# One stage for both first products: four sweeps over row tiles of the adjacency matrix and its transpose

### Which function is being tuned?

```python
def _message(X, A, W):
    deg = jnp.sum(A, axis=1, keepdims=True)
    A_norm = A / jnp.where(deg > 0, deg, 1.0)
    return A_norm @ X @ W
X_in = _message(X, A, W_in)
X_out = _message(X, A.T, W_out)
...
x = _layernorm(x + X_in + X_out)
x = _layernorm(x + L1(x, adj))     # out_degree-scaled adj @ x, W, relu
x = _layernorm(x + L2(x, adj))     # two Chebyshev convolutions: four products with adj
x = _layernorm(x + L3(x, adj))     # two attention layers masked by adj
```

### What does the change do?

The first stage and pass "in" become one stage of 128 half-row tiles, in four sweeps of 32: adj's first 2048 columns, those of adj.T (a new input `adj_r`, adj transposed outside the kernel), then the other 2048 columns of both. All tiles but nine (`WHOLE`) are split. The loads use the six-slot ring of the passes. ScalarE sums the rows of every tile as it makes the high part, and these sums give the degrees of both products; the column sums on VectorE and the degree matmuls are gone. The first layer's norm is done inside sweep four for chunks 0 to 3 and during the first chunk of pass "l1" for chunks 4 to 7. The normed rows stay in SBUF (in `t1t`), and pass "l1" adds them from there; the GpSimd sum that rebuilt them is gone.

```diff
+    WHOLE = (0, 1, 2, 113, 116, 119, 122, 125, 127)
...
+        Z_AT = {(NT if k < 4 else 3 * NT) + 3 + 2 * (k % 4): k for k in range(NCH)}
+        Z_OUT_AT = {T + 4: k for T, k in Z_AT.items()}
+        W_AT = {2 * NT + 3 + 2 * c: c for c in range(4)}
+        NORM_AT = {105: 0, 109: 1, 115: 2, 119: 3}
...
             load_x(0)
-            for i in range(2 * NO):
-                sweep, n = divmod(i, NO)
-
-                sp.wait_ge(o_pe, i + 1)
-                sp.wait_ge(o_act, OT * (i + 1))
-                sp.wait_ge(o_dve, i + 1)
-                src = adj[n * OT * P:(n + 1) * OT * P, sweep * OC:(sweep + 1) * OC]
-                if i == 0:
-                    for t in range(OT):
-                        sp.dma_start(pair_tile(i, t), src[t * P:(t + 1) * P, :]).then_inc(first_in[t], 16)
-                    load_x(1)
-                else:
-                    sp.dma_start(ring[:, i % FR, :].rearrange("p (t c) -> p t c", t=OT),
-                                 src.rearrange("(t p) c -> p t c", p=P)).then_inc(loaded[i % FR], 16)
-                if i in (3, 4):
-                    load_x(i - 1)
-
             for T in range(TILES):
-                c, g = divmod(T, NG)
-                if T < RAW:
-
-                    done = 2 * NO + T // 2 + 1
-                    sp.wait_ge(o_pe, done)
-                    sp.wait_ge(o_act, OT * done)
-                    sp.wait_ge(o_dve, done)
-                else:
-                    sp.wait_ge(mm_done, T - RAW + 1)
-                sp.dma_start(raw_tile(T), adj_t[c % NCH, g]).then_inc(tile_in[T % RAW], 16)
+                wait_some(sp, mm_done, T - RAW + 1)
+                if T < FT:
+                    sweep, u = divmod(T, NT)
+                    half = slice(sweep // 2 * OC, (sweep // 2 + 1) * OC)
+                    src = (adj, adj_r)[sweep % 2][u * P:(u + 1) * P, half]
+                else:
+                    c, g = divmod(T - LATE, NG)
+                    src = adj_t[c % NCH, g]
+                if T == 0:
+                    for h in range(2):
+                        part = slice(h * OC // 2, (h + 1) * OC // 2)
+                        sp.dma_start(raw_tile(T)[:, part], src[:, part]).then_inc(first_in[h], 16)
+                else:
+                    sp.dma_start(raw_tile(T), src).then_inc(tile_in[T % RAW], 16)
...
+            def messages(T):
+
+                sweep, u = divmod(T, NT)
+                out = [psum[:, 4 * (sweep % 2) + b, :] for b in range(OC // CH)]
+                if sweep == 0 and u in [part.start for part in X_PARTS]:
+                    pe.wait_ge(x0_in[[part.start for part in X_PARTS].index(u)], 16)
+                if u == 0 and sweep == 2:
+                    pe.wait_ge(z_ready, 4)
+                if u == 0 and sweep == 3:
+                    pe.wait_ge(y_used, 4)
+                if T in WHOLE:
+                    tile = raw_tile(T)
+                    if T > 0:
+                        landed(pe, T)
+                    for b in range(OC // CH):
+                        if T == 0 and b % 2 == 0:
+                            pe.wait_ge(first_in[b // 2], 16)
+                        if b == OC // CH - 1:
+
+                            pe.wait_ge(high_made, T + 1)
+                        last = nc.tensor.matmul(out[b], x0[:, u, :], tile[:, b * CH:(b + 1) * CH],
+                                                start=(u == 0), stop=(u == NT - 1))
+                else:
+                    high, low = flat(high_tile(T)), flat(low_tile(T))
+                    if sweep == 0:
+                        pe.wait_ge(x0_low, len([k for k in X_SPLIT if X_SPLIT[k].start <= u]))
+                    pe.wait_ge(high_made, T + 1)
+                    for part in range(2):
+                        for b in range(OC // CH):
+                            nc.tensor.matmul(out[b], xs0[:, part, u, :], high[:, b * CH:(b + 1) * CH],
+                                             start=(u == 0 and part == 0), stop=False)
+                    pe.wait_ge(low_made, lows(T))
+                    for b in range(OC // CH):
+                        last = nc.tensor.matmul(out[b], xs0[:, 0, u, :], low[:, b * CH:(b + 1) * CH],
+                                                start=False, stop=(u == NT - 1))
+                last.then_inc(mm_done, 1)
...
+            def out_rows(k):
+
+                pe.wait_ge(consts, 16 * N_CONSTS)
+                pe.wait_ge(z_copied, k + 1)
+                for t in range(TPC):
+                    last = nc.tensor.matmul(psum[:, k % 4, t * D:(t + 1) * D], stage[k % 4][:, t * P:(t + 1) * P],
+                                            w_out_s[:, :], start=True, stop=True)
+                last.then_inc(z_rows, 1)
+
+            def in_products(c):
+
+                pe.wait_ge(agg_act, c + 1)
+                for t in range(TPC):
+                    last = nc.tensor.matmul(psum[:, 4 + c % 4, t * D:(t + 1) * D], stage[c % 4][:, t * P:(t + 1) * P],
+                                            w_in_s[:, :], start=True, stop=True)
+                last.then_inc(y_ready, 1)
...
+            for T in range(FT):
+                messages(T)
+                if T in Z_AT:
+                    out_rows(Z_AT[T])
+                if T in W_AT:
+                    in_products(W_AT[T])
+                if T - 3 in NORM_AT:
+                    in_columns(NORM_AT[T - 3])
+
+            for T in range(FT, TILES):
+                c, g = divmod(T - LATE, NG)
                 multiply(T)
-                if T == 1:
-                    degrees(1)
-                if T == 3:
-                    out_rows(1)
-                if c >= 1 and g == (1 if kind_of(c - 1) in ELU_KINDS else 0):
+                if c == NCH:
+
+                    if g < 2:
+                        in_products(4 + 2 * g)
+                        in_products(5 + 2 * g)
+                    if 3 <= g < 7:
+                        in_columns(g + 1)
+                    continue
...
             def low(T):
+                if T in WHOLE:
+                    return
...
+            def add_in(c):
+
+                ve.wait_ge(y_ready, c + 1)
+                for t in range(TPC):
+                    node = c * TPC + t
+                    last = nc.vector.scalar_tensor_tensor(
+                        x0[:, node, :], psum[:, 4 + c % 4, t * D:(t + 1) * D], inv_r[:, node:node + 1],
+                        x0[:, node, :], ALU.mult, ALU.add)
+                last.then_inc(y_used, 1)
...
+            def in_norm(c):
+                ve.wait_ge(rstd_ready, c + 1)
+                for t in range(TPC):
+                    last = nc.vector.tensor_scalar(in_ys(c)[:, t, :], x0[:, c * TPC + t, :], mv[:, t, 0:1],
+                                                   rstd[:, t:t + 1], ALU.subtract, ALU.mult)
+                last.then_inc(ys_ready, 1)
...
-                    ve.wait_ge(xr_made, k + 1)
-                    steps.inc(nc.vector.scalar_tensor_tensor(rs[:, :, :], rs[:, :, :], 0.0, xr[:, k % 2],
+                    steps.inc(nc.vector.scalar_tensor_tensor(rs[:, :, :], rs[:, :, :], 0.0, in_ys(k),
                                                              ALU.max, ALU.add))
                     steps.wait()
-                    ve.sem_inc(xr_used, 1)
...
+                if T in (74, 82):
+
+                    c = 0 if T == 74 else 2
+                    out_degrees(slice(c * TPC, (c + 2) * TPC))
+                    add_in(c)
+                if T in (76, 84):
+                    add_in(1 if T == 76 else 3)
+                if T == 97:
+                    out_degrees(slice(4 * TPC, NT))
+                if T == 98:
+                    mixed_degrees()
+                if T in (104, 114, 121):
+                    c = 2 * (104, 114, 121).index(T)
+                    in_degrees(slice(c * TPC, (c + 2) * TPC))
+                if T in NORM_AT:
+                    add_out(NORM_AT[T])
+                    in_moments(NORM_AT[T])
+                if T - 2 in NORM_AT:
+                    in_norm(NORM_AT[T - 2])
+                if T - 5 in NORM_AT:
+                    split_low(NORM_AT[T - 5])
+                if T in (123, 125):
+                    add_out(4 if T == 123 else 5)
+
+            for c in range(NCH, CHUNKS):
+                before = kind_of(c - 1)
                 for g in range(NG):
-                    low(NG * c + g)
-                    if c == 0 and g == 2:
-                        scales(1)
-                    if c == 0 and g == 4:
-                        residuals(1, slice(0, 2))
-                    if c == 0 and g == 5:
-                        residuals(1, slice(2, 4))
-                    if c == 0 and g == 6:
-                        row_scales()
-                    if before is None:
+                    low(NG * c + g + LATE)
+                    if c == NCH:
+
+                        if g == 0:
+                            in_degrees(slice(6 * TPC, NT))
+                            add_out(6)
```

(223 more changed lines are left out.)

167 lines of the change are left out of this document (62 added, 105 removed).

### What did one profiled run look like?

One profiled execution on the slowest core, in us unless ns is written; L12 is line 12 of the kernel. 1 busy time (PEld: TensorE's weight loads), 2 busy tenths in 40 slices (PEclk: granted clock), 3 DMA queues, 4 the chain that ended last, 5 costly groups with the idle time before them and its releaser, 6 DMA issues. The chain is left out here.

```text
span 2403.6 us, 33634 instructions
## 1 busy us (share of the span) xinstructions
PE 2330.3 (97%) x12800; PEld 1958.5 (81%) x12800; DVE 2107.9 (88%) x2720; ACT 1594.7 (66%) x1975; POOL 331.0 (14%) x331
## 2 busy tenths in 40 slices
PE   7999999999999999999999979999999799999997
PEld 3565888877788888888888869999999689999996
DVE  6998899999988888888899988888888689999995
ACT  5655677766677666677777656666666566666664
POOL 1000011245200000000023421111110211111111
PEclk9999999999999999999999989999999899999999
DMA  9877899989999988899999754444444355444440
GB/s 355 330 283 303 303 368 361 365 344 361 360 384 378 363 344 344 329 373 381 376 357 354 272 207 146 146 146 145 145 145 146 106 161 151 151 151 150 150 132 14
DMA packets 109551, 623.75 MB, mean 260 GB/s; under 512 B 12240, under 2 KB 14544, under 8 KB 52048
## 3 DMA queue, kind: packets, MB, share of 16 engines
q1 hardware_dynamic: 104752, 608.22, 69.8%
q0 software_dynamic: 4640, 13.38, 1.6%
HBM read 613.16 MB, written 8.39 MB: 259 GB/s over the span
## 5 line engine op out<-in xcount | busy, mean ns | idle before, releaser
L645 DVE TENSOR_TENSOR low_ring<-raw_ring,high_ring 128x2048 fp32r<-128x2048 f32 x384 | 880.6, 2308 | 104.9 <-ACT high_ring L1124 99.9
L1124 ACT ACTIVATE high_ring<-raw_ring 128x2048 fp32r<-128x2048 f32 x384 | 732.7, 1915 | 261.8 <-PE psum L484 251.5
L479 PE MATMUL psum<-high_ring,xs 128*128 128x512 f32 x1536 | 606.5, 395 | 2.1 <-ACT high_ring L1124 2.1
L480 PE MATMUL psum<-high_ring,xs 128*128 128x512 f32 x1536 | 599.1, 390 | 0.0
L1239 ACT ACTIVATE pt_h<-psum 128x512 fp32r<-128x512 f32 x512 | 296.0, 599 | 282.6 <-PE psum L579 271.9
L949 DVE TENSOR_TENSOR pt_l<-psum,pt_h 128x512 fp32r<-128x512 f32 x512 | 341.2, 686 | 109.4 <-ACT pt_h L1239 103.0
L567 PE MATMUL psum<-pt_h,xs 128*128 128x256 f32 x2048 | 421.7, 289 | 2.3 <-DVE pt_l L949 2.2
L484 PE MATMUL psum<-low_ring,xs 128*128 128x512 f32 x1536 | 411.0, 389 | 1.2 <-DVE low_ring L645 1.2
L567 PEld LDWEIGHTS psum<-pt_h,xs 128*128 128x128 f32 x2048 | 334.3, 190 | 12.4 <-DVE pt_l L949 7.6
L484 PEld LDWEIGHTS psum<-low_ring,xs 128*128 128x128 f32 x1536 | 288.3, 188 | 62.0 <-DVE low_ring L645 2.0
L479 PEld LDWEIGHTS psum<-high_ring,xs 128*128 128x128 f32 x1536 | 289.1, 188 | 60.7 <-issue 2.5
(11 more groups left out here) (157 smaller groups left out, 2038.4 us busy)
## 6 DMA issues: line engine op xcount, KB each, us to landing
raw_ring<-in_adj_t_dram SPq DMA_DIRECT2D x384, 1024.0 KB, 4.9
ring<-in_adj_dram SPq DMA_DIRECT2D x256, 512.0 KB, 3.7
ring<-in_adj_dram SPq DMA_DIRECT2D x31, 2048.0 KB, 8.2
x_d<-tmp_r POOLq DMA_DIRECT2D x16, 256.0 KB, 4.6
ring<-in_adj_dram SPq DMA_DIRECT2D x2, 1024.0 KB, 6.8
xr<-x_d POOLq DMA_DIRECT2D x8, 256.0 KB, 6.8
h_d<-hy POOLq DMA_DIRECT2D x16, 128.0 KB, 2.3
x_s<-x_d POOLq DMA_DIRECT2D x16, 128.0 KB, 4.5
```

Source lines behind the costliest of these rows:

```text
L479: nc.tensor.matmul(o, xs[p % 2][:, 0, u, :], high[:, j, :], start=(u == 0), stop=False)
L480: nc.tensor.matmul(o, xs[p % 2][:, 1, u, :], high[:, j, :], start=False, stop=False)
L645: nc.vector.tensor_tensor(flat(low_tile(T)), raw_tile(T), flat(high_tile(T)).bitcast(fp32), ALU.subtract).then_inc(low_made, 1)
L1124: nc.scalar.activation(flat(high_tile(T)), raw_tile(T), ACT.Copy).then_inc(high_made, 1)
```

### How fast was the old version?

| what | value |
|---|---|
| time, median of 3 | 2406.5 us (2404.44 to 2406.94) |
| profiled execution | 2405.34 us, span 2403.6 us |
| busy in the span | PE 97%, VectorE 88%, ScalarE 66%, GpSimd 14% |
| busy, 300 to 360 us (pass "in") | PE 60.00 of 60, VectorE 57.43, DMA share 0.97, 368 GB/s |
| busy, 180 to 240 us (first stage) | PE 57.69 of 60, VectorE 53.25, DMA share 0.79, 306 GB/s |
| busy, 540 to 600 us (pass "l1") | PE 57.75 of 60, VectorE 59.28, DMA share 0.93, 361 GB/s |
| first matmul of the first stage | starts at 7.13 us |
| first matmul of pass "in" | starts at 235.94 us |
| matmuls with w_in_s (after one tile of the next chunk) | the first starts at 271.1 us, the last of the eighth chunk at 433.9 us |

### What was predicted before the run?

TensorE was taken as the bound: 7 us start, 33 whole tiles, 326 split tiles and 15 small matmuls make 381, about 385 with waits, 45 less; the seam returns 12, net -33, so 2373 us, between 2354 and 2393.

### Faster or slower?

The edit saved 1.4% of the run time.

| | before | after |
|---|---|---|
| time, median | 2406.72 us (2404.44 to 2407.56) | 2372.39 us (2369.87 to 2373.33) |
| ratio to before | | 0.9855, interval 0.9843 to 0.9866 |
| span of the profiled execution | 2403.6 us | 2368.1 us |
| first matmul of pass "l1" (all first products done) | 430.4 us | 382.3 us |
| first matmul with w1 (pass "l1" one chunk and one tile on) | 456.8 us | 427.4 us |

The kernel is 34 us faster. The starts in the last four rows, read from the two traces, say where: the first products end 48.1 us earlier; the seam, the first chunk of "l1", gives 18.7 of them back (the lead falls to 29.4); the rest of "l1" wins 7.8 (37.2); up to the attention layers the lead stays at 37.2, and the spans end 35.5 us apart. TensorE is busy for 410.66 of the first 430.40 us before and for 372.62 of the first 382.30 us after.

What follows compares the result with a forecast made beforehand.

Steps and rivals of the forecast that it cites:

- The main cause: First stage and pass "in": TensorE sets the time, busy for 60.00 and 57.69 of 60 us, VectorE close behind.
- The relief of VectorE: First products: column sums leave VectorE, whose only cost on a split tile is 2.29 us, below 2.74.
- The tile swap: First products: 31 tiles go from whole fp32 to split and win about 0.9 us each, 27 us.
- The price of a whole tile: First products on TensorE: a whole fp32 tile takes 144.9 / 40 = 3.6 us, a split one 2.74.
- The degree matmuls: After the sweeps: these matmuls, 3.6 us a sweep, leave TensorE.
- The end of the first products: End of the new first stage: about 385 us with some waits, against near 430 before, 45 us less.
- the 64 small matmuls: In the sum for the new first stage: 64 small fp32 matmuls at 0.23 us, 15 us.
- The seam: First chunk of "l1", holding four chunks' small work: costs about 12 us, given back from the gain.
- 40 us of VectorE work: First chunk of "l1": lows, adds, statistics, norms and smaller steps on VectorE, about 40 us; a chunk took 23 before.
- 7 us of the work be done ahead: Seam: of VectorE's about 40 us of work, some 7 us can be done ahead.
- The waits of some 55 us: Late sweep four and seam run at VectorE's and GpSimd's in-order chain: 2416 us; slower was given 0.07.
- The loads: Sweeps: bytes loaded stay the same, pass "in" already moves 368 GB/s, so no new bound from the DMA.

### Why was the prediction right, and where its terms were off?

Forecast were 2373 us, between 2354 and 2393; measured were 2372.39. The main cause was right: in the first stage and pass "in" TensorE's work sets the time, and the change takes work from it. Up to the end of the first products (both products of the first layer) TensorE is busy for 410.66 us before and for 372.62 after. With 31 tiles made whole again the changed kernel takes 2389.97 us, 17.6 more, although VectorE then has less to do; and the kernel before without VectorE's column sums, a third of that engine's load left, takes 2404.36 us against 2405.95 (ratio 0.9992, interval 0.9983 to 1.0002). So the largest single gain is the swap of whole fp32 tiles for split ones, half as large as the 34 us that are left of all gains and losses. The relief of VectorE gave no time by itself. That it made room for the subtractions of the additional split tiles, 2.29 us each, is argued from VectorE's load (58.5 of 60 us busy in a stretch of the first stage before), and no run tried it.

The terms, one by one:

- **The tile swap, forecast 27 us: too high.** The price of a whole tile was its group's busy time divided by the count, 144.9 / 40 = 3.6 us. That mean holds the slow start, where the first two took 8.5 us, and a slow tile of 5.4 us behind the first degree matmuls. But without these three it is still 3.5, as a tile's recorded time runs on past the next tile's first matmul: a whole tile is recorded with 3.59 us, and the split one behind it starts after 3.03. From start to start three whole tiles in a row take 9.90 us and one alone 3.03, so a further one 3.43; and in an even stretch (97.92 to 123.29 us, five whole and three split tiles, 25.37 us) that leaves 2.73 for a split one. The difference is 0.70, not 0.9; the run measured 17.6 us for the 31. The Trainium skill says why a whole tile is dearer ("FP8 and Floating Point Precision", section "TensorE Precision Notes"): a true fp32 product takes four passes through the array. The trace agrees: four matmuls in 3.43 us are 16 passes of 0.21 us, against the twelve fp32r matmuls of a split tile, 0.23 us each.
- **The degree matmuls, forecast 7 us: too low.** Sixteen fp32 matmuls of one column after each sweep took 3.5 us, as read. What the forecast left out is what followed: the tile behind them ran at a granted clock of 0.64 the first time and 0.51 the second, a mix of the 2.4 and the 1.2 GHz level and nearly the lower level alone. It took 4.82 us the first time and 4.42 the second, where the same tiles take 3.12 and 2.83 behind a single degree matmul. With one matmul in place of sixteen the kernel before takes 2396.66 us, 9.5 less, and the next tile runs at a clock of 1.00.
- **The end of the first products, forecast near 385 us: 382.3.** It is 48.1 us earlier than the 430.4 of before, where 45 were forecast. The two gains that the forecast names, 27 and 7, make only 34 of these 45. It came to 45 by adding up the new stage from its start, and so left out the waits and slow tiles of the old one without a price for them. (Of the 64 small matmuls in that sum, 15 us, 16 stand in the seam, behind this point.) By the runs, tiles are 18.8 of the 48.1 us (with 31 tiles made whole again the first products end that much later) and the degrees about 10. Some small matmuls, moved behind that point into the first chunk of "l1", are 3 to 4. The remaining 15 or so are the earlier start (1.5), a wait of 5.6 us before 39.80 us for a high part of ScalarE, which had itself waited 9.9 us for a part of x to land, the slow tile behind it (5.25 us for 2.73, 39.80 to 45.05 us in the kernel before), and smaller waits. They are read from the trace, where TensorE's idle time up to this point falls from 19.7 to 9.7 us; no run tried them alone.
- **The seam, the first chunk of "l1", forecast 12 us: 18.7.** The bottleneck was named rightly, and 40 us of VectorE work was a fair sum: VectorE is busy for 39.4 us there. (40 less 7 less the 23 of a usual chunk is 10; the forecast wrote 12.) The chunk with its first next tile takes 45.1 us for 26.4 before. Two steps failed. The forecast let 7 us of the work be done ahead; in the trace about 3.5 were (one subtraction, one set of degrees and the start of an addition). And it left out VectorE's own waits in the seam, for TensorE's products, ScalarE's high parts and GpSimd's power: it is idle for 5.7 of the 45.1 us. So one round of VectorE, from one subtraction to the next, takes 6.95 us where TensorE needs a tile every 2.7 to 3.6, TensorE waits at four tiles (8.7 us in all), and behind two of these waits four matmuls take 2.08 us instead of 1.07. With three quarters of VectorE's small work of that chunk taken away (12 us, every hand-over between the engines kept) the kernel takes 2360.28 us, 12.1 less, and the seam is 10.1 us shorter. The waits of some 55 us that the forecast named as the strongest way to the other side did not come: TensorE is busy for 20.00 of 20 us up to 380 us, and idle for 10.3 us in the seam.
- **Pass "l1", not forecast: 7.8 us won.** The prediction priced nothing for the GpSimd sum that the change drops. It ran off the path, but VectorE's subtractions in the pass were slower with it (mean 2415 ns, 2285 without it), and VectorE has no slack in that pass: TensorE's waits for VectorE's rows ahead of the matmuls with w1 fall from 8.3 to 1.7 us. With that sum alone put back the changed kernel takes 2380.42 us, 8.0 more. The Trainium skill has the rule ("SBUF — State Buffer", section "Who interferes with whom"): a VectorE instruction with two SBUF inputs contends with a GpSimd instruction that reads SBUF. The trace agrees that they contend: with the sum put back the mean is 2399 ns.
- **The loads, forecast as no new bound: right.** They reached 397 GB/s from 60 to 120 us, with TensorE busy for 60.00 of 60. The DMA share there is 1.00, so little room is left.

So the total was nearer than its terms, and that is luck. The end of the first products came 3 us better than forecast, the seam cost 7 us more, and pass "l1" won 8 us unforeseen; the attention layers took 2 us more in the one pair of traces, which no run explains. Within the first of these the tile swap, priced 9 us too high, was made up by the clock behind the degrees and by waits of the first stage that went as well.

### What carries over to other kernels?

Price a matmul tile from start to start in an even stretch at full clock, not from a group's mean, and ask of an engine that is as busy as the bottleneck what happens if its work is halved: here VectorE was busy for 58.5 of 60 us in a stretch of the first stage, and taking two thirds of its work there away changed nothing. Look also at what runs beside the binding engine: an off-path GpSimd operation can be worth its removal for the neighbour it slows. When small work is moved out of many chunks into one, compare the time from one unit of the binding engine's feed to the next (6.95 us for 2.7 to 3.6 here) with the consumer's pace.

### What did the runs show of the hardware that was not expected?

- Sixteen matmuls of one column each, which TensorE ran back to back and busy for 3.60 of 3.60 us, were followed by a granted clock of 0.64 over the next 4.8 us, and the second set by 0.51 over 3.5 us; with one such matmul the clock stayed at 1.00.
- With GpSimd's sum put back into pass "l1" of the changed kernel, one such sum of 128x512 spans 7.26 us in the records, from 467.65 us, and three VectorE subtractions ran beside it from 469.27 to 477.06 us. They took 7.79 us, where two undisturbed ones take 4.49 and three so about 6.7; the longest subtraction of the pass took 3386 ns, where 2284 is the median. VectorE is delayed by about 1 us a sum, not for the sum's whole span; the Trainium skill's "SBUF — State Buffer", section "SBUF: two separate sides", has the port pair locked for a whole instruction, and where this differs from the spans here, the measured delay is what counts.
